# Halved loads of the first edge steps, one load on another queue, and a later, spread forming of T in the second visit

## What was changed

The edges of steps 0 to 4 of the first visit are loaded as two halves of 512 columns each (step 0 was already), with a semaphore for each first half; ScalarE's first conversion of such a step waits for that half alone. The load of the second pair of x goes from GpSimd's queue to SyncE's, right behind that of the first pair. In the second visit the parts of T of both groups are formed at other steps: the first group at VectorE's steps 4, 6 and 8 in place of 3, 4 and 5, the second at 10, 12 and 14 in place of 6, 9 and 11, and ScalarE's shares to match. Later visits are as they were.

```diff
--- before.py
+++ after.py
@@ -41,6 +41,8 @@
     STEPS = PAIRS // PASSES
     TILES = WIDTH // P
     SLOTS = 8
+
+    HALVED = 5
     RING = 2
     OUTS = 4
     WARM_UP = 16
@@ -203,7 +205,7 @@
         t_high = sem("t_high")
         t_ready = sem("t_ready")
         edges_loaded = [sem(f"edges_loaded{r}") for r in range(SLOTS)]
-        first_half_loaded = sem("first_half_loaded")
+        half_loaded = [sem(f"half_loaded{t}") for t in range(HALVED)]
         added = sem("added")
         converted = sem("converted")
         subtracted = sem("subtracted")
@@ -309,13 +311,15 @@
             nc.gpsimd.memset(eps[:, :], EPS).then_inc(consts_ready, 1)
 
 
-            for k in (1, 0):
-                pool.dma_start(edges[:, 0, k:k + 5:4, :], adj[0:2 * P, k * H:(k + 1) * H].rearrange(
-                    "(q p) c -> p q c", p=P)).then_inc(first_half_loaded if k else edges_loaded[0], 16)
-            for t in range(1, STEPS):
-                if t == 1 or t % 2 == 0:
+            for t in range(STEPS):
+                if t and t % 2 == 0:
                     load_first_pairs(group_of(t))
-                load_edges(0, t)
+                if t < HALVED:
+                    for k in (1, 0):
+                        pool.dma_start(edges[:, t, k:k + 5:4, :], adj[2 * t * P:2 * (t + 1) * P, k * H:(k + 1) * H].rearrange(
+                            "(q p) c -> p q c", p=P)).then_inc(half_loaded[t] if k else edges_loaded[t], 16)
+                else:
+                    load_edges(0, t)
                 if t == STEPS - 2:
                     load_first_pairs(group_of(STEPS))
             for v in range(1, VISITS):
@@ -359,8 +363,9 @@
                 sp.wait_ge(norm_step, NORM_STEPS * n + NORM_STEPS)
                 sp.dma_start(out_tiles[tile], rows[:, k]).then_inc(stored[k], 16)
 
-            first = first_group(0)
-            sp.dma_start(raw_tiles(first.raw), columns(0, 1)).then_inc(first.loaded[0], 16)
+            for g in range(SUMLESS):
+                group = first_group(g)
+                sp.dma_start(raw_tiles(group.raw), columns(g, 1)).then_inc(group.loaded[0], 16)
             for v in range(1, FIRST + 2):
                 load_pairs(v)
                 if v == 1:
@@ -542,8 +547,8 @@
 
             def convert_plain(v, t, wait_ring=True):
                 slot, ring = t % SLOTS, t % RING
-                if t == 0 and not wait_ring:
-                    act.wait_ge(first_half_loaded, 16)
+                if isinstance(v, int) and v == 0 and t < HALVED:
+                    act.wait_ge(half_loaded[t], 16)
                 else:
                     act.wait_ge(edges_loaded[slot], v * (16 * STEPS // SLOTS) + (16 * (t // SLOTS) + 16))
                 if wait_ring:
@@ -563,7 +568,7 @@
                 slot, ring = t % SLOTS, t % RING
                 if wait_ring:
                     act.wait_ge(multiplied, products(v, t - RING, 7))
-                elif t == 0:
+                if t < HALVED:
                     act.wait_ge(edges_loaded[slot], 16)
                 nc.scalar.activation(s_ring[:, ring, A21:A22 + 1, :], edges[:, slot, 0:5:4, :],
                                      ACT.Copy).then_inc(converted, 1)
@@ -654,15 +659,16 @@
                             copy_product(v - 1, 0)
                     if t == 1 and not after_plain:
                         copy_product(v - 1, 3)
+
                     if after_plain:
-                        if t == 2:
+                        if t == 4:
                             split_blocks(first_group(group_of(STEPS)))
-                        if t == 4:
+                        if t == 6:
                             split_sums(first_group(group_of(STEPS)))
                     if group is not None:
-                        if t == 7:
+                        if t == (10 if after_plain else 7):
                             split_blocks(group)
-                        if t == 9:
+                        if t == (12 if after_plain else 9):
                             split_sums(group)
                     if c_done is not None:
                         if t == 2:
@@ -739,10 +745,10 @@
                                         flat(t_parts[:, group.slots, T1:T4 + 1, :]).bitcast(fp32),
                                         ALU.subtract).then_inc(t_ready, 1)
 
-            def add_edges(v, t, first=False):
+            def add_edges(v, t):
                 slot = t % SLOTS
-                if first:
-                    dve.wait_ge(first_half_loaded, 16)
+                for half in half_loaded[t:t + 2] if isinstance(v, int) and v == 0 else []:
+                    dve.wait_ge(half, 16)
                 for k in range(2):
                     dve.wait_ge(edges_loaded[slot + k], v * (16 * STEPS // SLOTS) + (16 * (t // SLOTS) + 16))
                 two = edge_words[:, slot:slot + 2]
@@ -892,7 +898,7 @@
                             split_sums(first_group(group_of(t - 2)))
                         if t:
                             sum_blocks(first_group(group_of(t)))
-                        add_edges(0, t, t == 0)
+                        add_edges(0, t)
                     count_edges(0, 0, t, t > 0, plain=True)
                 split_sums(first_group(group_of(STEPS - 1)))
 
@@ -915,18 +921,18 @@
                     if t >= 3:
                         count_edges(v, c, t)
                     if after_plain:
-                        if t == 3:
+                        if t == 4:
                             sum_blocks(first_group(group_of(STEPS)))
-                        if t == 4:
+                        if t == 6:
                             split_blocks(first_group(group_of(STEPS)))
-                        if t == 5:
+                        if t == 8:
                             split_sums(first_group(group_of(STEPS)))
                     if group is not None:
-                        if t == 6:
+                        if t == (10 if after_plain else 6):
                             sum_blocks(group)
-                        if t == 9:
+                        if t == (12 if after_plain else 9):
                             split_blocks(group)
-                        if t == 11:
+                        if t == (14 if after_plain else 11):
                             split_sums(group)
                     if c_done is not None:
                         if t == 4:
```

## The program it belongs to

```python
# x: 8192 x 256 float32; adj: 8192 x 8192 int32, zeros and ones, sparse; U: 256 x 256 float32
a = adj.astype(float32)
deg = sum(a, axis=0)
agg = einsum('ji,jd->id', a, x) / deg[:, None]
y = relu(einsum('id,kd->ik', agg, U))
x = layernorm(x + y, axis=-1)      # (x - mean) / sqrt(var + 1e-5)
```

## The kernel as it stood

| What | Value |
|---|---|
| median of 3 runs | 904.15 us (903.9 to 904.55) |
| profiled execution, its own time | 904.32 us |
| its span in the profile | 902.5 us |
| TensorE matmul busy (PE) | 889.8 us, 99%, 3968 instructions |
| TensorE weight loads (PEld) | 732.6 us, 81% |
| VectorE (DVE) | 807.4 us, 89% |
| ScalarE (ACT) | 657.4 us, 73% |
| GpSimd (POOL) | 211.3 us, 23% |
| granted TensorE clock, mean | 0.996 |
| software queue of DMA (GpSimd's) | 81.02 MB, 86.4% of 16 engines' span |
| hardware queue of DMA (SyncE's) | 31.99 MB, 11.4% |

### Profiler output for the unedited kernel

The page is one execution under the profiler, slowest core; times in us unless marked ns, Lnnn a source line. Parts: engine busy times, 40 slices in busy tenths (PEclk is TensorE's granted clock), DMA queues, the critical chain, the costliest instruction groups (busy, mean ns, idle before and its releaser), DMA issues. The chain is left out here.

```text
span 902.5 us, 12820 instructions
## 1 busy us (share of the span) xinstructions
PE 889.8 (99%) x3968; PEld 732.6 (81%) x3968; DVE 807.4 (89%) x1174; ACT 657.4 (73%) x889; POOL 211.3 (23%) x296
## 2 busy tenths in 40 slices
PE   8999999999999999999999999999999999999995
PEld 7888888888888888888888888888888888888884
DVE  4879999898989899898989999999999999999886
ACT  6887667676767666776667787777877777778674
POOL 6312212131222222131223113121121221311302
PEclk9999999999999999999999999999999999999998
DMA  9999989899897979899897999999989999899961
GB/s 140 175 152 164 126 116 121 111 107 110 116 121 110 121 108 121 102 114 114 115 121 92 129 171 95 146 138 126 150 122 137 143 121 148 131 129 147 96 178 53
DMA packets 100001, 113.67 MB, mean 126 GB/s; under 512 B 6832, under 2 KB 95664, under 8 KB 98800
## 3 DMA queue, kind: packets, MB, share of 16 engines
q0 software_dynamic: 73584, 81.02, 86.4%
q1 hardware_dynamic: 26368, 31.99, 11.4%
HBM read 297.53 MB, written 16.78 MB: 348 GB/s over the span
## 5 line engine op out<-in xcount | busy, mean ns | idle before, releaser
L471 PE MATMUL acc<-s_ring,t_parts 128*128 128x512 f32 x3360 | 789.3, 394 | 0.3 <-ACT s_ring L551 0.2
L471 PEld LDWEIGHTS acc<-s_ring,t_parts 128*128 128x128 f32 x3360 | 629.5, 188 | 136.3 <-DVE s_ring L755 4.1
L755 DVE TENSOR_TENSOR s_ring<-edges 128x1536 fp32r<-128x1536 uint8 x240 | 421.1, 1754 | 53.0 <-PE acc L471 43.0
L559 ACT ACTIVATE s_ring<-edges 128x1024 fp32r<-128x1024 uint8 x240 | 253.6, 1057 | 169.1 <-DVE edges L749 100.6
L271 POOL DMA_DIRECT2D edges<-adj x255 | 185.0, 747 | 587.5 <-DVE deg_bytes L764 435.0
L551 ACT ACTIVATE s_ring<-edges 128x1024 fp32r<-128x1024 uint8 x256 | 268.0, 1047 | 9.9 <-DMA edges<-adj 6.2
L764 DVE TENSOR_TENSOR deg_bytes<-deg_bytes,edges 128x512 uint16 (+1 forms) x256 | 107.4, 419 | 2.3
L749 DVE TENSOR_TENSOR edges<-edges 128x1024 uint16<-128x1024 uint16 x128 | 87.6, 685 | 2.4 <-DMA edges<-adj 1.6
L600 ACT ACTIVATE x_raw<-rows,neg_mean 128x256 f32<-128x256 f32 x56 | 28.6, 510 | 46.0 <-DVE neg_mean L851 45.8
L430 PE MATMUL acc<-s_ring,t_parts 128*128 128x512 f32 x192 | 49.3, 391 | 1.7 <-ACT s_ring L551 1.7
L430 PEld LDWEIGHTS acc<-s_ring,t_parts 128*128 128x128 f32 x192 | 35.8, 188 | 9.7 <-ACT s_ring L551 2.5
(11 more groups left out here) (78 smaller groups left out, 327.9 us busy)
## 6 DMA issues: line engine op xcount, KB each, us to landing
edges<-adj POOLq DMA_DIRECT2D x255, 256.0 KB, 11.3
c_first<-c_sb SPq DMA_DIRECT2D x8, 1024.0 KB, 3.8
x_raw<-x SPq DMA_DIRECT2D x14, 512.0 KB, 10.6
x_raw<-x SPq DMA_DIRECT2D x56, 128.0 KB, 7.2
c_sb<-c_first POOLq DMA_DIRECT2D x14, 512.0 KB, 7.3
out<-rows SPq DMA_DIRECT2D x56, 128.0 KB, 5.9
x_raw<-x POOLq DMA_DIRECT2D x5, 512.0 KB, 14.7
c_sb<-x POOLq DMA_DIRECT2D x4, 512.0 KB, 16.7
```

The costliest lines, as they stand in the source:

```text
L471: done = nc.tensor.matmul(acc[b][:, :], t_parts[:, place_of(v, t), part * PRODUCTS + f, :], s_ring[:, ring, s, :], start=(t == 0 and part ...
L559: nc.scalar.activation(s_ring[:, ring, S1:A22 + 1, :], edges[:, slot, 2:5:2, :], ACT.Copy).then_inc(converted, 1)
L755: nc.vector.tensor_tensor(s_ring[:, ring, S3:S4 + 1, :], edges[:, slot, 1:4, :], edges[:, slot, 0:3, :], ALU.subtract).then_inc(subtracted, 1)
```

## Timing with the edit

New time over old: 0.9981, so close to no change.

The changed kernel takes 903.22 us (median of 14 executions, 901.33 to 905.99) against 904.92 us before (14, 903.9 to 905.82): a ratio of 0.9981 with a 95% interval of 0.9973 to 0.9990, so 0.9 to 2.4 us faster. So the two traces show almost none of the gain as a whole, and have to be read in stretches and beside other traces.

A forecast was written before the change was run, and what follows sets the result against it. The prediction took TensorE to bound the kernel and summed 904.15 - 1.0 (start) - 1.1 (second visit) to about 902.1 us, with 8 chances in 10 between 900.9 and 903.9 us.

The forecast's parts named there:

- The start: First visit: closing TensorE's stand before step 1 gains 0.7 to 1.2 us, likeliest 1.0.
- the 1.15 us that TensorE stood before step 1: First visit: step 1's conversion starts some 1.3 us earlier or more, enough to close the whole 1.15 us.
- 0 to 0.4 us for x of the second pair: First visit: x on the other queue shares the engines with the very first half, costing 0 to 0.4 us.
- step 2's data 1.8 us ahead: First visit: step 2's data, at 14.90 us, move ahead by about 1.3 + 0.5 us, opening no new gap.
- The second visit, forecast at 1.1 us: Second visit: spreading T removes TensorE's waits for VectorE's difference of edges, gaining 0.8 to 1.2 us, likeliest 1.1.
- VectorE's spread work: Second visit: same work over eleven steps, one part of T each, keeps VectorE about 1 us ahead of TensorE.
- The other way that the forecast named: Halves cost up to 3.6 us a step against 2.59; the stream falls behind TensorE by step 4, about 1.5 us.
- The 904.8 us given for that case: Kernel time if halves cost more than half a load each, with a new wait in the second visit.
- Visits after that are unchanged: Visits after the second: no change, so both gains of 1.0 and 1.1 us should last to the end.

## Afterwards

### Why the time came out as forecast, and the reasons did not

**The measured 1.7 us.** The forecast had two gains, one at the start and one in the second visit, where the T parts of x are formed, and none after it. (T stands for the sums and splits of x that VectorE and ScalarE form.) The kernel went from 904.92 to 903.22 us, and the largest gain that its traces show has nothing to do with when edges or x arrive. Visits 3 to 9, whose code is the same, take 355.7 us in both traces of the changed kernel and 356.7 us in both of the kernel before: 1.0 us less. The cause is the waits that the halved loads bring to the lists of VectorE and ScalarE in the first visit. With eight such waits alone added to the kernel before, on semaphores long reached and with every load as it was, these visits took 355.7 us and the kernel 903.5 us against 905.4, a ratio of 0.9980, as much as the whole change; of those 1.9 us its trace shows 1.1. In the loop of visits 3 to 8 VectorE's first work, a combination of products, then starts 0.74 us after ScalarE's copy begins in place of 0.87 us (at the first pass, of 1.11 us), and TensorE's wait for VectorE at step 4 is shorter by as much. Why added waits ahead of the loop do that was not shown; that they do, at all six passes, was.

**The start, forecast at 1.0 us, brought nothing in the traces.** The forecast took the 1.15 us that TensorE stood before step 1 of the first visit, and allowed 0 to 0.4 us for x of the second pair sharing the DMA engines with the first half of edges. This is the step that failed first. The gap did close, but with that x load on SyncE's queue the first half came late: step 0 started at 8.63 and 8.94 us in the changed kernel and at 8.79 us with the x load moved alone, where it started at 7.24 and 7.26 us before, so 1.4 to 1.7 us and not 0.4. In one more trace, with the halves and the x load moved but T formed as before, it was 0.3 us, no more than with the halves alone, so the size varies between executions. The second visit began at 66.97 and 66.88 us against 66.69 and 66.90.

The Trainium skill, DMA: Bandwidth & Descriptors, in "Issuing engines are not separate DMA queues", says that loads issued by different engines interleave on the same 16 DMA engines. That agrees with a late first half, but it does not account for its size: x had landed by 4.1 to 4.3 us in all four traces with it on SyncE's queue, and the first half landed at 6.3 to 7.7 us in them, against 5.9 to 6.3 us in the other six. Moving x also changes what stands behind the first half in GpSimd's own queue, edges in place of 256 KB of x, and that was not tried apart.

The forecast also had step 2's data 1.8 us ahead, so that no gap would open there. Its first half landed at 14.3 to 15.1 us in the five traces with halves, against 14.9 to 15.4 us for the whole load in the five others. With the halves kept and the x load put back, step 0 started at 7.12 us and the second visit at 66.13 us, 0.6 to 0.8 us of the 1.0, with 0.41 us lost before step 2. But with the same loads and T as before it was 7.55 and 66.81 us, so how much of that the place of the x load brings is open.

**The second visit, forecast at 1.1 us, brought 0.0 and 0.4 us.** From its first weight load to that of visit 3 it takes 51.7 and 51.3 us in the two traces of the changed kernel, against 51.7 us in both before. VectorE's spread work was counted rightly: with T's new steps alone the three waits of TensorE for VectorE (1.2 us together) are gone and the visit takes 50.8 us. What the forecast left out is that the edges must be there. The sums of T used to fill the time in which VectorE would otherwise wait for them, and in the changed kernel it stood idle for 1.83 and 1.42 us in their place. With the halves the edges come later. The 22nd load of edges, needed at step 4 of this visit, lands at 77.1 to 78.6 us in the five traces with halves (issue plus time to landing, after: 56.9 + 21.7 = 78.6), and at 73.9 to 75.8 us in the five without (before: 56.6 + 17.8 = 74.4).

Two things add up in that. The first is a lag of the queue, which is full either way. Its rows over the first 80 us, in before and with the halves alone:

```profile
q0 software_dynamic: 8001, 10.73, 98.7%
```

```profile
q0 software_dynamic: 9001, 10.64, 100.2%
```

That is 0.09 MB less in 1000 packets more. (The changed kernel has 10.37 MB there, but 0.26 MB of the difference is the x load that went to the other queue.) The sixth load lands 0.9 us later on average over the five traces with halves than over the five without, the 21st 1.7 us later. The second is a collision: SyncE's store of 1 MB, issued at 67.4 to 68.5 us and landed at 77.2 to 79.2 us, leaves GpSimd's queue 0.10 MB from 73 to 76 us in before, where it moved 0.24 MB from 69 to 72 us. Without halves it is the 23rd load that takes longest in this stretch in four traces of five (4.3 to 5.6 us behind the 22nd); with halves it is the 22nd (5.0 to 5.5 us behind the 21st, in all five). So a lag of under 2 us became 3 us for the one load that VectorE waits for.

The other way that the forecast named, that halves cost up to 3.6 us a step against 2.59, was thus partly true in its outcome and not in its size: step 3 of the first visit, halved and with no x in between, landed 2.5 to 2.6 us behind step 2, as the whole load did. The halves did not halt TensorE at step 4 of the first visit, but ate into the gain of the other part 60 us later. The 904.8 us given for that case cannot be added up from its terms either: 1.5 us on top of the forecast is 903.6 us, and the new wait had no size.

**"Visits after that are unchanged" was wrong twice.** Besides the 1.0 us won in visits 3 to 9, visits 10 to 15 took 1.4 us more between VectorE's combinations after visits 9 and 15 (352.2 us against 350.8) and 0.9 us more by TensorE's weight loads (352.0 against 351.1), and they were so lengthened in all four traces with the x load on SyncE's queue and in none of the six others. There, VectorE's normalisation had a median of 0.65 us in place of 0.41, and in the changed kernel from 607 to 640 us the long ones were those beside GpSimd's issue of a load. That these make up the loss is argued from the traces and was not tried. Nor was it tried whether the load itself matters or only that GpSimd's and SyncE's lists have one instruction fewer and one more, as with the waits. And whether it is so in every execution is open: the single times of the kernel before gather at two levels some 1.2 us apart as well, and both its traces are of the lower, while both traces of the changed kernel lie above its medians, by 1.4 and 0.9 us.

**The sum.** By TensorE's weight loads, averaged over two traces each, the changed kernel gains 0.1 us up to the start of visit 3, 1.1 us in visits 3 to 9 and nothing in the rest, loses 0.9 us in visits 10 to 15, and so gains 0.2 us of span. That is less than the 1.7 us of the medians because the traced executions are longer than the median of the changed kernel and shorter than that of the kernel before; what the others did in visits 10 to 15 no trace shows. The range of 900.9 to 903.9 us around 902.1 us held the 903.22 us, and it did so by luck: the two gains that the forecast added up to 2.1 us came to 0.1 us in the traces, and the one that counted it did not know of.

### What to carry to other kernels

Before an early transfer is moved to an idle queue, ask what it will stand in front of: here, with 256 KB of x issued just ahead, the first piece that everything waits for came 1.4 to 1.7 us late in three traces of four. Before work is moved out of a place where an engine looks overloaded, ask what else that place was hiding; VectorE's sums covered the landing of edges. Before a full queue is given more to do, ask which large transfer of another queue its loads will meet if they slip. And where a change is worth a tenth or two of a per cent, run a kernel that has its side effects alone (here eight idle waits) and cut the traces at the same marks; the untouched loops can hold the larger part of the difference.

### What the runs showed of the hardware that was not expected

- Waits that are satisfied at once, added once ahead of loops, shortened the later passes through an unchanged loop body by about 0.12 us each (from 50.93 or 50.94 us a visit to 50.80 to 50.83, mean of visits 3 to 8 between VectorE's marks; all six traces with them against all four without). The place where it arises is VectorE's start after a wait, 0.16 us in place of 0.28 to 0.30 us behind the end of ScalarE's 0.58 us copy, and 0.53 us at the first pass.
- The same normalisation of 128x256 takes 0.41 us or 0.66 us beside the same issue of a load by GpSimd, and which of the two goes with a few nanoseconds: 154 of the 157 that start 150 to 158 ns after the issue are long, and 4 of the 120 that start 141 to 149 ns after it.
- A 1 MB store on SyncE's queue cut what GpSimd's full queue moved from 0.24 to 0.10 MB in 3 us.
- A pair of half loads lands as fast as a whole one (2.5 to 2.6 us a step) where nothing stands between. Yet over the first 80 us the queue moved 10.64 MB in 9001 packets with four more steps halved, and 10.73 MB in 8001 packets without.
